# A decoder layer on one core: five groups of fp32 matmuls on halves of TensorE's columns, in a new order

**Trace summary.** The page is one execution under the profiler, slowest core; times in us unless marked ns, Lnnn a source line. Parts: engine busy times, 40 slices in busy tenths (PEclk is TensorE's granted clock), DMA queues, the critical chain, the costliest instruction groups (busy, mean ns, idle before and its releaser), DMA issues.

```text
span 555.1 us, 13895 instructions
## 1 busy us (share of the span) xinstructions
PE 534.9 (96%) x4126; PEld 500.0 (90%) x4126; DVE 462.7 (83%) x1851; ACT 441.4 (80%) x1392; POOL 323.5 (58%) x586
## 2 busy tenths in 40 slices
PE   8999999999999999999999999999999999999990
PEld 6788999999999999999999999999999999988880
DVE  3589888988888888888898888888888798863697
ACT  4587888888888888888888888888778887763497
POOL 1145666656666665566665666666546664772286
PEclk9999999999999999999999999999999999999996
DMA  5111111011111111111101110110100110100034
GB/s 189 48 39 48 31 40 36 19 35 38 38 38 38 38 38 38 38 31 36 36 16 32 38 38 28 47 38 28 48 26 24 31 58 1 28 13 2 11 127 166
DMA packets 21635, 23.48 MB, mean 42 GB/s; under 512 B 2401, under 2 KB 19426, under 8 KB 21474
## 3 DMA queue, kind: packets, MB, share of 16 engines
q1 hardware_dynamic: 21602, 23.08, 13.3%
HBM read 18.88 MB, written 4.19 MB: 42 GB/s over the span
## 4 chain that ended last, share of the span: by engine, by line
PE 84%; DVE 6%; ACT 3%; DMA 2%; issue 1%; POOL 1%; SPq 0%; POOLq 0%; DVEq 0%
PE gate_banks L409 13%; PE bank L403 8%; PE bank L404 7%; PE bank L405 7%; PE bank L701 5%; PE bank L667 5%; PE gate_banks L684 4%; PE bank L719 3%; PE banks L593 3%; PE banks L711 3%; PE banks L560 3%; PE bank L531 2%; PE bank L539 2%; PE banks L567 2%; PE banks L552 2%; PE banks L600 2%
## 5 line engine op out<-in xcount | busy, mean ns | idle before, releaser
L409 PE MATMUL gate_banks<-state,gate_u 128*128 128x64 f32 x768 | 101.3, 267 | 0.3 <-DVE state L2136 0.3
L409 PEld LDWEIGHTS gate_banks<-state,gate_u 128*128 128x128 f32 x768 | 96.7, 191 | 3.8 <-DVE state L2084 1.9
L1977 DVE TENSOR_SCALAR x<-bank,mv,rstd 128x128 f32<-128x128 f32 x128 | 44.1, 402 | 2.3 <-POOL rstd L2922 1.6
L2934 POOL TENSOR_TENSOR x_lo<-x1T,x_hi 128x256 fp32r<-128x256 f32 x32 | 23.6, 739 | 36.0 <-ACT x1T L1369 33.2
L403 PE MATMUL bank<-sw_hi,x_lo 128*128 128x512 f32 x96 | 41.6, 434 | 0.0
L2946 POOL TENSOR_TENSOR x_lo<-x2T_all,x_hi 128x256 fp32r<-128x256 f32 x32 | 23.6, 738 | 28.3 <-ACT x_hi L1399 24.1
L403 PE MATMUL bank<-n_hi,sw_lo 128*128 128x256 f32 x128 | 39.1, 305 | 0.0
L404 PE MATMUL bank<-sw_lo,x_hi 128*128 128x512 f32 x96 | 38.1, 397 | 0.0
L405 PE MATMUL bank<-sw_hi,x_hi 128*128 128x512 f32 x96 | 38.0, 396 | 0.0
L405 PE MATMUL bank<-n_hi,sw_hi 128*128 128x256 f32 x128 | 35.8, 280 | 0.0
L404 PE MATMUL bank<-n_lo,sw_hi 128*128 128x256 f32 x128 | 35.7, 279 | 0.0
(11 more groups left out here) (228 smaller groups left out, 1981.5 us busy)
## 6 DMA issues: line engine op xcount, KB each, us to landing
xT<-x_cols SPq DMA_DIRECT2D x32, 128.0 KB, 2.1
x_attn<-x_rows SPq DMA_DIRECT2D x32, 128.0 KB, 2.0
x_mlp<-x_rows SPq DMA_DIRECT2D x32, 128.0 KB, 2.1
ctxT<-ctx_cols SPq DMA_DIRECT2D x32, 128.0 KB, 2.1
out<-x_all SPq DMA_DIRECT2D x14, 256.0 KB, 2.0
wts<-weights SPq DMA_DIRECT2D x1, 1285.0 KB, 7.2
out<-x_all SPq DMA_DIRECT2D x4, 128.0 KB, 1.7
con<-consts SPq DMA_DIRECT2D x1, 320.0 KB, 4.5
```

Of the source, the lines that this page charges most:

```text
L409: return pe.matmul(gate(g, k), gate_u[:, g, :], state[:], start=False, stop=True, skip_group_check=True)
L1977: ins = dve.tensor_scalar(dst[:, t, :], src[t] if isinstance(src, list) else src[:, t, :], mv[n][:, t, 0:1], rstd[n][:, t:t + 1], ALU.subt ...
L2934: pool.tensor_tensor(x1_lo[:], x1T[:], x1_hi[:].bitcast(F32), ALU.subtract).then_inc(x1lo_p, 1)
```

**Old kernel.**

| quantity | value |
|---|---|
| median of 3 runs | 557.58 us (557.41 to 557.71) |
| the profiled execution | 556.94 us, span 555.1 us |
| TensorE matmul busy | 534.9 us (96%), 4126 records |
| TensorE weight load busy | 500.0 us (90%), 4126 records |
| VectorE busy | 462.7 us (83%) |
| ScalarE busy | 441.4 us (80%) |
| GpSimd busy | 323.5 us (58%) |
| chain that ended last | TensorE 84%, VectorE 6%, ScalarE 3% |
| gate matmuls | 768 records of 128x64, 101.3 us, mean 267 ns |

**Reference program.**

```python
# 1. linear attention with random features, 2 heads, then an MLP
qp, kp = phi(x @ Wq * scale, omega), phi(x @ Wk * scale, omega)   # exp features, 128 per head
# step over the tokens of a sequence: S += k v^T, s += k, out = q S / (q s + eps)
h = layernorm(x + attn @ Wo);  x = layernorm(x + relu(h @ W1 + b1) @ W2 + b2)
# 2. retention over the context: xpos-turned queries and keys, decayed causal scores
scores = einsum(qh, kh) * decay_mask;  x = layernorm(x + scores @ (ctx @ Wv))
# 3. a gated cell that steps over the SEQUENCES (128 steps, 64 rows each)
f, i = sigmoid(x_t @ wf.T + c @ uf.T + bf), sigmoid(x_t @ wi.T + c @ ui.T + bi)
g = tanh(x_t @ wc.T + c @ uc.T + bc);  c = f * c + i * g
x = layernorm(x + tanh(x @ wo.T + c_final @ uo.T + bo))
```

**Patch.** In five groups of matmuls the stationary operand is cut into its columns 0 to 63 and 64 to 127, and each half writes its own 64 partitions of the result: the gates, the second layer, the attention and retention scores, the weighted values (`attend`) and the retained values. A block has 32 such matmuls, which become 64. In the scores each half also moves 64 columns, those of its own sequence, where 128 were moved before; the masks on VectorE read this compact square twice and write the same 128x128 weights as before. All other matmuls stay whole.

The matmuls on halves stand together in three stretches of a turn of the loop. The orders of all engines and of the loads are new, as is the share-out of the banks; steps 0 and 1 of the cell stand just ahead of and just behind the second layer. The second layer of a block is done one turn later than before (block i-3).

```diff
+        def both(of, n):
+            return of.rearrange("p (j n) -> p j n", j=n).unsqueeze(2).broadcast_to([P, n, 2, SEQ])
+        def masked(table, n):
+            return c(table).rearrange("p (s n) -> p s n", s=2).unsqueeze(1).broadcast_to([P, n, 2, SEQ])
...
             def gate_matmul(g, k):
-                return pe.matmul(gate(g, k), gate_u[:, g, :], state[:], start=False, stop=True, skip_group_check=True)
+                for half in HALVES:
+                    mm = pe.matmul(gate(g, k)[half, :], gate_u[:, g, half], state[:], start=False, stop=True,
+                                   skip_group_check=True)
+                return mm
...
             def second_layer1(b):
...
-                        mm = pe.matmul(Y[:, t * P:(t + 1) * P], hidden[:, f, t * P:(t + 1) * P], w("w2")[:, f * P:(f + 1) * P],
+                        for half in HALVES:
+                            mm = pe.matmul(Y[half, t * P:(t + 1) * P], hidden[:, f, t * P:(t + 1) * P][:, half],
+                                           w("w2")[:, f * P:(f + 1) * P], start=(f == 0 and t == 0), stop=(f == FC - 1),
...
              def attention_scores0(b):
...
-                    at = (0 * HEADS + h) * P
-                    mm = pe.matmul(ASC[:, at:at + P], featT[:, 0, (HEADS + h) * P:(HEADS + h + 1) * P],
-                                   featT[:, 0, h * P:(h + 1) * P], start=True, stop=True)
+                    at = (0 * HEADS + h) * SEQ
+                    for half in HALVES:
+                        mm = pe.matmul(ASC[half, at:at + SEQ], featT[:, 0, (HEADS + h) * P:(HEADS + h + 1) * P][:, half],
+                                       featT[:, 0, h * P:(h + 1) * P][:, half], start=True, stop=True)
...
              def attend0(b):
...
-                    mm = pe.matmul(NUM[0][:, h * VW:(h + 1) * VW], attn_w[:, 0, h * P:(h + 1) * P],
-                                   values[:, 0, h, :], start=True, stop=True)
+                    for half in HALVES:
+                        mm = pe.matmul(NUM[0][half, h * VW:(h + 1) * VW], attn_w[:, 0, h * P:(h + 1) * P][:, half],
+                                       values[:, 0, h, :], start=True, stop=True)
...
               def decay_scores(b):
...
-                dve.tensor_tensor(ret_w[:], RSC[:, 0:BT].rearrange("p (t n) -> p t n", t=T),
-                                  c("decay").unsqueeze(1).broadcast_to([P, T, P]), ALU.mult).then_inc(rw_v, 1)
+                dve.tensor_tensor(ret_w[:].rearrange("p t (s n) -> p t s n", s=2),
+                                  both(RSC[:, 0:T * SEQ], T), masked("decay", T), ALU.mult).then_inc(rw_v, 1)
```

More of the change, by code:

```diff
@@ L515, in state_sum, with second_layer0, second_layer1, retention_scores @@
                 pe.matmul(bank[2][:, 0:D], state2[:].rearrange("p a b -> p (a b)"), out_u[:], start=False, stop=True).then_inc(f_add_mm, 1)
+            def second_layer0(b):
+                pe.wait_ge(relu01_a, b + 1)
+                for f in (0, 1):
+                    for t in range(T):
+                        for half in HALVES:
+                            mm = pe.matmul(Y[half, t * P:(t + 1) * P], hidden[:, f, t * P:(t + 1) * P][:, half],
+                                           w("w2")[:, f * P:(f + 1) * P], start=(f == 0 and t == 0), stop=(f == FC - 1),
+                                           skip_group_check=True)
+            def second_layer1(b):
+                pe.wait_ge(relu23_a, b + 1)
+                for f in (2, 3):
+                    for t in range(T):
+                        for half in HALVES:
+                            mm = pe.matmul(Y[half, t * P:(t + 1) * P], hidden[:, f, t * P:(t + 1) * P][:, half],
+                                           w("w2")[:, f * P:(f + 1) * P], start=(f == 0 and t == 0), stop=(f == FC - 1),
+                                           skip_group_check=True)
+                mm.then_inc(y1_mm, 1)
+            def retention_scores(b):
+                pe.wait_ge(kT_p, b + 1)
+                pe.wait_ge(qT_p, b + 1)
+                for t in range(T):
+                    r = slice(t * P, (t + 1) * P)
+                    for half in HALVES:
+                        mm = pe.matmul(RSC[half, t * SEQ:(t + 1) * SEQ], kT[:, r][:, half], qT[:, r][:, half],
+                                       start=True, stop=True)
+                mm.then_inc(rsc_mm, 1)
             def step1_cand(b):
@@ L532, in turn_features1, with turn_features0 @@
                 mm.then_inc(feat_T1, 1)
+            def turn_features0(b):
+                pe.wait_ge(exp0k_a, b + 1)
+                for j in range(4):
+                    mm = pe.transpose(FEAT_T[0][:, j * P:(j + 1) * P], feat[:, 0, j * M:(j + 1) * M], ident)
+                mm.then_inc(feat_T0, 1)
             def retention_output(b):
-                pe.wait_ge(rv_a, b + 1)
                 pe.wait_ge(rw_v, b + 1)
@@ L577, in first_layer0, with attention_scores0, attention_scores1 @@
                 mm.then_inc(hid0_mm, 1)
+            def attention_scores0(b):
+                pe.wait_ge(featT0_a, b + 1)
+                for h in range(HEADS):
+                    at = (0 * HEADS + h) * SEQ
+                    for half in HALVES:
+                        mm = pe.matmul(ASC[half, at:at + SEQ], featT[:, 0, (HEADS + h) * P:(HEADS + h + 1) * P][:, half],
+                                       featT[:, 0, h * P:(h + 1) * P][:, half], start=True, stop=True)
+            def attention_scores1(b):
+                pe.wait_ge(featT1_a, b + 1)
+                for h in range(HEADS):
+                    at = (1 * HEADS + h) * SEQ
+                    for half in HALVES:
+                        mm = pe.matmul(ASC[half, at:at + SEQ], featT[:, 1, (HEADS + h) * P:(HEADS + h + 1) * P][:, half],
+                                       featT[:, 1, h * P:(h + 1) * P][:, half], start=True, stop=True)
+                mm.then_inc(asc1_mm, 1)
             def step2_cand(b):
@@ L587, in step2_gates, with project_vqk1, turn_x1 @@
                 gate_matmul(1, 2).then_inc(gates2_mm, 1)
+            def project_vqk1(b):
+                if first(b):
+                    pe.wait_ge(value_lo_v, 1)
+                pe.wait_ge(xlo_p, b + 1)
+                r = slice(1 * P, 2 * P)
+                three(VQ[1][:], x_lo[:, r], x_hi[:, r], s("front", sw_lo)[:, 512:1024], s("front", sw_hi)[:, 512:1024]).then_inc(vqk1_mm, 1)
+            def turn_x1(b):
+                pe.wait_ge(x1_v, b + 1)
+                turn(X1_T, x1).then_inc(x1_T, 1)
             def attend0(b):
@@ L599, in attend1, with retained_values, step3_cand, step3_gates @@
                 for h in range(HEADS):
-                    mm = pe.matmul(NUM[1][:, h * VW:(h + 1) * VW], attn_w[:, 1, h * P:(h + 1) * P],
-                                   values[:, 1, h, :], start=True, stop=True)
+                    for half in HALVES:
+                        mm = pe.matmul(NUM[1][half, h * VW:(h + 1) * VW], attn_w[:, 1, h * P:(h + 1) * P][:, half],
+                                       values[:, 1, h, :], start=True, stop=True)
                 mm.then_inc(num1_mm, 1)
-            def turn_x1(b):
-                pe.wait_ge(x1_v, b + 1)
-                turn(X1_T, x1).then_inc(x1_T, 1)
-            def project_vqk0(b):
+            def retained_values(b):
+                for t in range(T):
+                    for half in HALVES:
+                        mm = pe.matmul(V[half, t * P:(t + 1) * P], ctxT[:, t * P:(t + 1) * P][:, half], w("rv"),
+                                       start=True, stop=True)
+                mm.then_inc(v_mm, 1)
+            def step3_cand(b):
+                pe.wait_ge(state2_v, b + 1)
+                gate_matmul(2, 3).then_inc(cand3_mm, 1)
+            def step3_gates(b):
+                gate_matmul(0, 3)
+                gate_matmul(1, 3).then_inc(gates3_mm, 1)
+            def turn_x2(b):
+                pe.wait_ge(x2_v, b + 1)
+                turn(X2_T, x2).then_inc(x2_T, 1)
+            def project_z1(b):
                 if first(b):
-                    pe.wait_ge(value_lo_v, 1)
+                    pe.wait_ge(omega_lo0_v, 1)
                 pe.wait_ge(xlo_p, b + 1)
-                r = slice(0 * P, 1 * P)
-                three(VQ[0][:], x_lo[:, r], x_hi[:, r], s("front", sw_lo)[:, 512:1024], s("front", sw_hi)[:, 512:1024]).then_inc(vqk0_mm, 1)
+                r = slice(1 * P, 2 * P)
+                three(Z[1][:], x_lo[:, r], x_hi[:, r], s("front", sw_lo)[:, 0:512], s("front", sw_hi)[:, 0:512]).then_inc(z1_mm, 1)
             def first_layer1(b):
@@ L661, in queries, with project_vqk0 @@
                 three(Q[:, 0:BT], s("rq", sw_lo), s("rq", sw_hi), x1_lo[:], x1_hi[:]).then_inc(q_mm, 1)
-            def second_layer0(b):
-                for f in (0, 1):
-                    for t in range(T):
-                        mm = pe.matmul(Y[:, t * P:(t + 1) * P], hidden[:, f, t * P:(t + 1) * P], w("w2")[:, f * P:(f + 1) * P],
```

(300 more changed lines are left out.)

1929 lines of the change are left out of this document (875 added, 1054 removed).

**Predicted.** TensorE was taken as the bound; -1.2 - 0.7 + 1.0 = -0.9 us a block over some 30 blocks, about -27 us, took 557.6 to 531 us, between 512 and 582.

**Effect.** New time over old: 0.9498, so faster.

The changed kernel takes 529.77 us (528.74 to 530.05, 4 runs) against 557.55 us before (557.41 to 557.71, 4 runs). The ratio is 0.9498, with a 95% interval of 0.9482 to 0.9515: 27.8 us less. The profiled execution has a span of 527.0 us.

What follows compares the result with a forecast made beforehand.

Steps and rivals of the forecast that it cites:

- the next bound: VectorE, claimed to be full once TensorE's savings shorten the block to about 13.2 us, below the predicted 14.1 us.
- gates, 4 steps: Twelve gate matmuls, read as held by loading 128 weight columns; 64 per half takes half the time, 1.2 us less.
- scores, 6 matmuls: Six score matmuls of a block move 64 columns where they moved 128: 6 x 0.11 = 0.7 us less.
- second layer and values: Second layer, weighted and retained values still stream 128 or 129 columns, so nothing was booked for them.
- six switches: Each block goes in and out of halves three times; one 0.16 us pipeline drain each, together 1.0 us more.
- The rival: Weight loads of the two halves go one after the other, only switches stay: about 588 us; slower overall had 0.31.

**Why the prediction was right, and where two of its terms missed.**

**The main cause.** The time fell by 27.8 us (557.55 to 529.77) because the two column halves of TensorE work at the same time on the gates and scores, and TensorE was the bound. With the second layer's pairs both put on columns 0 to 63, same count, size and order, its first 16 records took 1.74 us instead of 0.87, and the kernel 584.83 us. With all five groups put back on 128 columns in the new order the kernel took 556.65 us (ratio 0.9982 to the kernel before, 0.9952 to 1.0011), so the order itself gave nothing that can be measured.

**What bounds the kernel.** The prediction held that TensorE has no gap and that what it gives back shortens the block, that is one turn of the loop over 256 tokens. The block went from 15.02 to 14.04 us, and TensorE still fills the stretch from 250 to 267 us at a granted clock of 1.00. VectorE, which the prediction named as the next bound at 13.2 us a block, was not reached: it is busy for 15.65 of 17.00 us.

**The ledger of a block.** The kernel with all matmuls whole in the new order (15.00 us a block) stands beside the changed one (14.04):

| term | predicted us | measured us | from |
|---|---|---|---|
| gates, 4 steps | -1.2 | -1.04 | 0.61 to 0.35 a step |
| scores, 6 matmuls | -0.7 | -0.66 | 0.45 to 0.23 for two |
| second layer and values | 0 | -0.1 | second layer 1.84 to 1.75 |
| six switches | +1.0 | +0.8 | about 0.14 each |
| sum | -0.9 | about -1.0 | 15.00 to 14.04 |

The time fell by 27.8 us, which is 29 times the 0.96 us of a steady block; the prediction counted some 30 of the 32 blocks.

**What a switch costs, and where it hides.** The spacing grows on both sides of a switch. Twelve gate records on halves hold 0.40 us to the next group when they are the first group of a stretch (step 0), 0.45 when they are the last (steps 1 to 3), and 0.50 when they are both, as step 0 was with the second layer put back on whole columns. So the first place costs 0.05 us, the last 0.10, and the gates themselves take 0.35. Other groups agree: the attention scores hold 0.28 us as the first group and the retention scores 0.23 inside a stretch; with the scores whole, the second part of the second layer became a last group and held 0.98 us instead of 0.88. The whole matmuls beside a switch are stretched too: three ahead of halves held 0.44 us instead of 0.35, and two turns behind halves 0.27 instead of 0.23.

**The gates were mis-sized.** The prediction took the gates as held by the load of 128 weight columns, and half the time for half the columns: 0.10 us less a matmul. They went from 0.61 / 3 = 0.204 to 0.35 / 3 = 0.117 us, 0.087 less. Whole, 64 moving columns (a gate, 0.204) take nearly as long as 128 (a score, 0.22), which agrees with the load as the limit. On halves a pair of records takes 0.35 / 6 = 0.058 us in the gates, 0.23 / 4 = 0.058 in the scores, both with 64 moving columns, and 0.87 / 8 = 0.109 in the second layer with 128. Half of that would be 0.055, an estimate, so on halves the time follows the moving columns, and this is argued to be what keeps the gates from half. No run of its own tests it.

**The switches were mis-sized, the other way.** The prediction booked one pipeline drain of 0.16 us for each, 1.0 us a block. A way into halves cost 0.09 + 0.05 us, a way out 0.10 + 0.02 to 0.05: about 0.14 us each and 0.8 us a block. The Trainium skill, in "TensorEngine Tiling (Array Packing)", section Key Properties, says that a change of tiling mode drains the engine; the wider spacings at every switch agree with it. The two misses, 0.16 us at the gates and 0.2 at the switches, cancel. That 531 us came so near to 529.77 is luck in part: either miss alone is worth about 5 us over 30 blocks.

**Switches are shared.** With the gates alone put back on whole columns the kernel took 564.84 us, and with the scores alone 559.74: each above the kernel before the change. With the second layer and the values put back it took 544.36. Above the changed kernel these are 35.1, 30.0 and 14.6 us, 79.7 together, but all five groups put back at once cost only 26.9. The rest is switches: four whole score records between halves held 0.64 us, against 0.45 among whole ones, and slowed their neighbours by 0.15.

**Second layer and values.** The prediction booked nothing for them, and their own time nearly bears this out (1.84 to 1.75 us, and 1.34 to 1.37 with the switch ahead of the values in it). But with these three groups put back the kernel lost 14.6 us, above all since the second layer stands between gates and scores on halves: whole, it stretched itself and its neighbours by 0.30 us a block. The prediction had this inside its count of three stretches, without saying what the count would be otherwise.

**The rival.** If the weight loads of two halves went one after the other, gates and scores would have gained nothing and the prediction had the time at 588 us. Its working there does not add up: 32 x 1.0 us on 557.6 is 590, and 588 comes of the 30 blocks of its main sum; either lies above the 582 that it gave as its upper end. The retention scores went from 0.45 to 0.23 us, so this did not happen. The Trainium skill, in "TensorEngine Tiling (Array Packing)", section Key Properties, says that different tiles load weights and multiply in parallel; the trace agrees.

**What to carry to other kernels.**

A small matmul that is held by its weight load, or one that multiplies a block-diagonal square, gains from being cut into two column halves, if TensorE is the bound and the halves stand next to each other in the order. Price the switches between whole and halves from the spacing of records on both sides, and read what a group itself takes from one that stands inside a stretch. Here a way in or out cost about 0.14 us, and whole matmuls between halves 0.30 to 0.34 more than their own time. Put neutral matmuls on halves too where that joins two stretches. Changes that share such switches are not additive: take them out one at a time and together.

**What was not expected of the hardware.**

- TensorE starts records out of the program's order when they are on different halves. With the second layer issued one half after the other, records of its second part started at 262.57 and 262.73 us while records of the first part started at 262.67 and 262.78; that kernel took 548.83 us where 584 was expected. With all of the second layer on columns 0 to 63, a retention score started at 254.50 us and the last record of the second layer at 254.60. The Trainium skill, in "TensorE: Matmul & The Clock Gate", section The mechanism, says that matmuls start and end strictly in program order; the starts measured here differ from it, and the measurement decides.
- Leaving halves is dearer into a whole gate (0.2 us) than into the turns (0.14 us), and most of the price of leaving is paid by the last group on halves: 0.10 us.
